# A decoder layer on one core: two batches prepared at a time, masked queries placed by transfers, contexts transposed on TensorE

### Which function is being tuned?

```python
x = x + self_attention(layernorm(x), W_qkv, b_qkv, W_out, b_out)      # 16 heads of 8 channels
x = x + cross_attention(layernorm(x), ctx_768, Wq, Wkv, Wproj, bproj) # 16 heads of 64, softmax over 1500 rows
x = x + expert_ffn(layernorm(x), ...)                                 # 8 experts, each takes its top 112 of 896 tokens

# self_attention: q, k, v = split(x @ W_qkv + b_qkv)
#   attn = softmax(q @ k.T) / sqrt(128); out = (attn @ v) @ W_out + b_out
# cross_attention: softmax((x @ Wq) @ (ctx @ Wk).T / 8) @ (ctx @ Wv) @ Wproj + bproj
```

### Which lines change?

Self attention and query folding work on a pair of batches: 56 rows of each stand in 64-row halves of 128 partitions, so one instruction of most steps serves both batches. The self-attention scores go from f32 to three f16 products (high and low parts). The masked queries `qblk` are no longer written by VectorE in one masked multiply; ScalarE and VectorE write `qs`, and 32 transfers a pair copy it head by head into a zeroed `qblk`. The folded queries come in four steps of four heads. The context transposes move from DMA to TensorE (24 transposes of 125x96 f16 a batch, steps `c0`, `c1`, `c2`), and ScalarE copies them out; ScalarE also adds the biases of q and k. The bias of v is folded into the output bias. Steps are spread anew over the half-chunks, in tables for even and odd batches.

```diff
-            def turn_context(b):
-                sp.wait_ge(cslo_ready, 2 * (b + 1))
...
-                for k in range(2):
-                    sp.dma_start_transpose(cT[b % 3][:, k, :, :], cs[b % 3][:, k, :, :].rearrange("p c e -> p (c e)")
-                                           ).then_inc(turned[b % 3], 16)
+            def place_queries(q):
+                sp.wait_ge(qkv_ready, q + 1)
...
+                for k in range(H):
+                    c = slice(k * DH, (k + 1) * DH)
+                    for a in range(2):
+                        sp.dma_start(qblk[c, a, :, k, :], qs[c, a, :, 0:N]).then_inc(q_placed, 16)
...
+            for b in range(B - 2):
+                if b % 2 == 0:
+                    place_queries(b // 2 + 1)
                 sp.wait_ge(cslo_ready, 2 * (b + 1))
+                load_context(b % 2, b + 2)
...
+PE_STEPS = [{'c1': (0, 'a'), 'c2': (2, 'a'), 'xT': (3, 'b'), 'qkv': (4, 'b'), 'S0': (9, 'b'), 'S1': (10, 'b'), 'PT0': (14, 'b'), 'PT1': (16, 'a'), 'PV': (17, 'b'), 'aoT': (18, 'b'), 'y': (19, 'b'), 'c0': (23, 'a')}, {'c1': (1, 'a'), 'c2': (3, 'a'), 'x1T': (0, 'b'), 'q0': (2, 'b'), 'q1': (5, 'a'), 'q2': (7, 'a'), 'q3': (14, 'b'), 'c0': (21, 'b')}]
+ACT_STEPS = [{'c1': 0, 'c2': 1, 'xT': 3, 'qkv': 4, 'exp': 13, 'cs': 13, 'PT0': 14, 'PT1': 16, 'aoT': 18, 'c0': 23}, {'c1': 1, 'c2': 3, 'x1T': 0, 'q0': 2, 'q1': 4, 'q2': 7, 'q3': 14, 'cs': 12, 'c0': 21}]
+DVE_STEPS = [{'stats1': 1, 'norm1': 1, 'qkv': 5, 'S0': 9, 'S1': 11, 'cs0': 17, 'cs1': 15, 'PV': 17, 'y': 20, 'norm2': 23}, {'x1T': 0, 'q0': 2, 'q1': 5, 'q2': 10, 'q3': 14, 'cs0': 13, 'cs1': 16}]
...
-                    for t in range(TILES):
-                        ins = pe.matmul(m[:, t * N:(t + 1) * N], q[:, t * P:(t + 1) * P], kT[:, :],
-                                        start=True, stop=True)
+                elif name in ("S0", "S1"):
+                    h = int(name[1])
+                    pe.wait_ge(q_placed, 2 * H * 16 * (q + 1))
...
+                        pe.matmul(o, hi[:, rows], kT[0][:, keys], start=True, stop=False)
+                        pe.matmul(o, hi[:, rows], kT[1][:, keys], start=False, stop=False)
+                        ins = pe.matmul(o, lo[:, rows], kT[0][:, keys], start=False, stop=True)
...
+                elif name in ("c0", "c1", "c2"):
...
+                    for j in range(GB):
+                        for a in range(2):
+                            ins = pe.transpose(m16[0:E, a, j, 0:KP], cs[q % 3][0:KP, a, GB * k + j, 0:E],
+                                               ident16[0:KP, 0:KP])
...
-                    for k in range(H // 2):
+                    for k in range(QH):
-                        pe.matmul(o, Mhi[:, first + k, :], x1Thi[:, :], start=True, stop=False)
+                        pe.matmul(o, Mhi[:, first + k, :], x1Thi[:, :, 0:N], start=True, stop=False)
...
+                elif name in ("c0", "c1", "c2"):          # ScalarE
+                    copy(cT[q % 2][0:E, :, k * GB:(k + 1) * GB, 0:KP], ...).then_inc(cT_ready, 1)
...
-                    dve.scalar_tensor_tensor(qblk[:, :, :], bc(m[:, 0:N], [C, H, N], 1), bq[:, 0:1],
-                                             bc(headmask[:, :], [C, H, N], 2), ALU.add, ALU.mult)
+                    act.activation(qs[:, 0, :, :].rearrange("c b n -> c (b n)"), m[:, 0:P], ACT.Identity, bias=bq[:, 0:1])
+                    act.activation(kT[0][:, :], m[:, P:2 * P], ACT.Identity, bias=bk[:, 0:1])
```

More of the change, by code:

```diff
@@ L55, in decoder_layer @@
     HALF = T // 2
+    PAIRS = B // 2
+    SLOT = 64
+    QG = 4
+    QH = H // QG
     ctx = ExitStack()
@@ L140, in decoder_layer @@
[L140 to L149, removed]
+        xin = early("xin", [P, PAIRS, C])
+        st = [early(f"st{k}", [P, 6]) for k in range(2)]
@@ new lines, in decoder_layer @@
+        mv = [early(f"mv{k}", [P, 2]) for k in range(2)]
+        ve = [early(f"ve{k}", [P, 1]) for k in range(2)]
+        rs = [early(f"rs{k}", [P, 1]) for k in range(2)]
+        xn = [early(f"xn{k}", [P, C]) for k in range(2)]
+        xT = early("xT", [C, P])
+        kT = [early(f"kT{k}", [C, P], F16) for k in range(2)]
+        qs = early("qs", [C, 2, 2, SLOT], F16)
+        v = early("v", [P, H, 2, DH + 1])
+        qblk = early("qblk", [C, 2, 2, H, N], F16)
+        es = early("es", [P, TILES, 2, N])
@@ L152, in decoder_layer @@
+        ep = early("ep", [P, TILES, 2, SLOT])
+        amax = early("amax", [P, 2, TILES])
+        arec = early("arec", [N, H, 2])
+        aT = early("aT", [P, ROWS])
+        ao = early("ao", [P, C])
+        aoT = early("aoT", [C, P])
+        x1Thi = early("x1Thi", [C, 2, SLOT], F16)
+        x1Tlo = early("x1Tlo", [C, 2, SLOT], F16)
         cf = [early(f"cf{i}", [KP, KC, E]) for i in range(2)]
-        cs = [early(f"cs{i}", [P, 2, KC, P], F16) for i in range(3)]
-        cT = [early(f"cT{i}", [P, 2, KC, P], F16) for i in range(3)]
@@ L220, in decoder_layer @@
         b2r = sb("b2r", [1, NE, C])
-        ld_x, ld_wq, ld_wkv, ld_qkv, ld_bias, ld_wproj, ld_small, ld_ffn, ld_late = (sem("ld_" + n) for n in (
-            "x", "wq", "wkv", "qkv", "bias", "wproj", "small", "ffn", "late"))
+        ld_x0, ld_x, ld_wq, ld_wkv, ld_qkv, ld_bias, ld_wproj, ld_small, ld_ffn, ld_late = (sem("ld_" + n) for n in (
+            "x0", "x", "wq", "wkv", "qkv", "bias", "wproj", "small", "ffn", "late"))
         ld_ctx = [sem("ld_ctx0"), sem("ld_ctx1")]
-        turned = [sem(f"turned{i}") for i in range(3)]
+        cT_ready = sem("cT_ready")
         stored = sem("stored")
@@ L247, in decoder_layer @@
         ones_ready = sem("ones_ready")
+        bvb_ready = sem("bvb_ready")
+        q_placed, v_ready, bias_full, bias_ready = (sem(n) for n in (
+            "q_placed", "v_ready", "bias_full", "bias_ready"))
+        pads_ready = sem("pads_ready")
         mx_full, mx_done, nmax_ready, mxT_full, mxT_ready = (sem(n) for n in (
@@ L254, in decoder_layer @@
         f_pe, f_dve, f_act, f_pool = (sem(n) for n in ("f_pe", "f_dve", "f_act", "f_pool"))
-        def count(p, h, per, off):
-            return p * (2 * per) + (h * per + off)
         def wait(eng, s, val):
[L263 to L272, removed]
+            if val > 0:
+                eng.wait_ge(s, val)
@@ new lines, in decoder_layer @@
+        FIRST = ["xT", "qkv", "S0", "S1", "PT0", "PT1"]
+        SECOND = ["PV", "aoT", "y", "x1T", "q0", "q1", "q2", "q3"]
+        ORDER = [[(n, 0) for n in FIRST] + [("c0", 0), ("c1", 0), ("c2", 0), ("c0", 1)],
+                 [(n, q) for q in range(PAIRS) for n in SECOND]]
+        for b in range(B):
+            if b + 1 < B:
+                ORDER[0] += [("c1", b + 1), ("c2", b + 1)]
+            if b % 2 == 0 and b < B - 2:
+                ORDER[0] += [(n, b // 2 + 1) for n in FIRST]
+            if b + 2 < B:
+                ORDER[0] += [("c0", b + 2)]
@@ L273, in decoder_layer @@
+        PLACE = {use: (k, n) for k in range(2) for n, use in enumerate(ORDER[k])}
+        READ = {"xT": (xT_ready, 1, 1), "qkv": (qkv_ready, 1, 1), "S0": (es_ready, 2, 1), "S1": (es_ready, 2, 2),
                 "PT0": (aT_ready, 2, 1), "PT1": (aT_ready, 2, 2), "PV": (ao_ready, 1, 1),
                 "aoT": (aoT_ready, 1, 1), "y": (x1_ready, 1, 1), "x1T": (x1Tlo_ready, 1, 1),
[L275 to L298, removed]
@@ L301, in decoder_layer @@
[L301 to L310, removed]
+                "q0": (qlo_ready, QG, 1), "q1": (qlo_ready, QG, 2), "q2": (qlo_ready, QG, 3),
+                "q3": (qlo_ready, QG, 4), "c0": (cT_ready, GROUPS, 1), "c1": (cT_ready, GROUPS, 2),
@@ new lines, in decoder_layer @@
+        TURN = [[20, 21], [20, 21]]
+        assert all(sum(m) == NMAX and len(m) == CHUNKS for m in MAXIMA)
+        PE_STEPS = [{'c1': (0, 'a'), 'c2': (2, 'a'), 'xT': (3, 'b'), 'qkv': (4, 'b'), 'S0': (9, 'b'), 'S1': (10, 'b'), 'PT0': (14, 'b'), 'PT1': (16, 'a'), 'PV': (17, 'b'), 'aoT': (18, 'b'), 'y': (19, 'b'), 'c0': (23, 'a')}, {'c1': (1, 'a'), 'c2': (3, 'a'), 'x1T': (0, 'b'), 'q0': (2, 'b'), 'q1': (5, 'a'), 'q2': (7, 'a'), 'q3': (14, 'b'), 'c0': (21, 'b')}]
+        ACT_STEPS = [{'c1': 0, 'c2': 1, 'xT': 3, 'qkv': 4, 'exp': 13, 'cs': 13, 'PT0': 14, 'PT1': 16, 'aoT': 18, 'c0': 23}, {'c1': 1, 'c2': 3, 'x1T': 0, 'q0': 2, 'q1': 4, 'q2': 7, 'q3': 14, 'cs': 12, 'c0': 21}]
@@ new lines, in decoder_layer, with due @@
+        DVE_STEPS = [{'stats1': 1, 'norm1': 1, 'qkv': 5, 'S0': 9, 'S1': 11, 'cs0': 17, 'cs1': 15, 'PV': 17, 'y': 20, 'norm2': 23}, {'x1T': 0, 'q0': 2, 'q1': 5, 'q2': 10, 'q3': 14, 'cs0': 13, 'cs1': 16}]
+        def due(steps, b, place):
+            for name, at in steps[b % 2].items():
+                if at == place:
+                    if name in ("c1", "c2"):
+                        if b + 1 < B:
+                            yield name, b + 1
+                    elif b + 2 < B:
+                        yield name, b + 2 if name in ("c0", "cs", "cs0", "cs1") else b // 2 + 1
@@ L312, in chunk, with wait_low, mx_bank @@
+        def wait_low(eng, b, i):
```

(301 more changed lines are left out.)

436 lines of the change are left out of this document (192 added, 244 removed).

### What does the profiler show before the change?

How to read it: one execution, slowest core, us unless ns; L and a number is a source line. 1 busy time by engine, 2 the same in 40 slices (tenths; PEclk the granted TensorE clock), 3 DMA queues, 4 the chain that set the end, 5 groups by cost and what they waited for, 6 DMA issues and landing times.

```text
span 813.4 us, 20265 instructions
## 1 busy us (share of the span) xinstructions
PE 765.5 (94%) x8253; PEld 583.2 (72%) x8253; DVE 619.9 (76%) x1263; ACT 495.4 (61%) x1028; POOL 53.9 (7%) x114
## 2 busy tenths in 40 slices
PE   5998999999999999999999999999999999996797
PEld 4764777777777777777777777777777767644586
DVE  3355979797979797979797979797979796428833
ACT  2323777777777777777777777777777778504141
POOL 3000000001010101010101010101010000002300
PEclk9999999999999999999999999999999999998599
DMA  6302081203030303020202030302020200010000
GB/s 175 79 3 66 2 220 57 69 1 69 2 69 2 69 2 69 2 69 2 69 1 69 2 69 2 69 2 69 2 40 2 40 2 2 4 27 1 1 1 24
DMA packets 59667, 30.96 MB, mean 38 GB/s; under 512 B 50959, under 2 KB 55303, under 8 KB 59480
## 3 DMA queue, kind: packets, MB, share of 16 engines
q1 hardware_dynamic: 58796, 29.53, 15.7%
q10 hardware_dynamic: 780, 0.15, 0.1%
HBM read 16.16 MB, written 0.46 MB: 20 GB/s over the span
## 4 chain that ended last, share of the span: by engine, by line
PE 83%; DVE 13%; issue 1%; DMA 1%; ACT 1%; POOL 0%; SPq 0%; DVEq 0%
PE bank L596 9%; PE bank L575 9%; PE bank L597 8%; PE bank L598 8%; PE bank L615 7%; PE bank L617 6%; PE bank L616 6%; DVE mx L1189 5%; PE bank L543 3%; PE bank L533 3%; PE bank L786 3%; PE bank L626 2%; PE bank L539 2%; DVE plo L1203 2%; PE bank L562 1%; PE bank L561 1%
## 5 line engine op out<-in xcount | busy, mean ns | idle before, releaser
L999 ACT ACTIVATE prob<-bank 125x512 f32<-125x512 f32 (+1 forms) x384 | 208.9, 544 | 157.6 <-PE bank L598 153.4
L1203 DVE TENSOR_TENSOR plo<-prob,phi 125x512 f16<-125x512 f32 (+1 forms) x384 | 236.2, 617 | 69.1 <-ACT phi L1001 66.0
L1189 DVE TENSOR_REDUCE mx<-bank 128x1 f32<-128x500 f32 x336 | 217.8, 673 | 9.8 <-PE bank L575 7.9
L1001 ACT ACTIVATE phi<-bank 125x512 f16<-125x512 f32 (+1 forms) x384 | 207.1, 539 | 0.0
L615 PE MATMUL bank<-cs,phi 125*128 125x97 f16 x1344 | 204.9, 208 | 1.0 <-DVE plo L1203 0.5
L617 PE MATMUL bank<-cs,plo 125*128 125x97 f16 x1344 | 203.7, 207 | 0.0
L616 PE MATMUL bank<-cs,phi 125*128 125x96 f16 x1344 | 203.1, 206 | 0.0
L616 PEld LDWEIGHTS bank<-cs,phi 125*128 125x128 f16 x1344 | 131.6, 98 | 34.1 <-issue 0.3
L615 PEld LDWEIGHTS bank<-cs,phi 125*128 125x128 f16 x1344 | 131.7, 98 | 26.2 <-DVE plo L1203 3.8
L596 PE MATMUL bank<-qhi,cT 97*125 97x512 f16 (+1 forms) x384 | 142.4, 371 | 0.6 <-ACT qhi L938 0.4
L597 PE MATMUL bank<-qlo,cT 96*125 96x512 f16 (+1 forms) x384 | 136.8, 356 | 0.0
(11 more groups left out here) (198 smaller groups left out, 989.9 us busy)
## 6 DMA issues: line engine op xcount, KB each, us to landing
cf<-in_ctx SPq DMA_DIRECT2D x16, 562.5 KB
fc<-in_L_ffn_fc2s SPq DMA_DIRECT2D x1, 2048.0 KB, 17.5
wkv<-in_L_xattn_Wkv SPq DMA_DIRECT2D x1, 768.0 KB, 9.3
wq<-in_L_xattn_Wq SPq DMA_DIRECT2D x1, 512.0 KB, 6.5
wproj<-in_L_xattn_Wproj SPq DMA_DIRECT2D x1, 512.0 KB, 19.1
cT<-cs SPq DMA_TRANSPOSE x32, 4.1
xin<-in_x SPq DMA_DIRECT2D x1, 448.0 KB
x1p<-x SPq DMA_DIRECT2D x2, 224.0 KB
```

Source lines behind the costliest of these rows:

```text
L999: act.activation(prob[i % 3][:, 0:HW[g]], src, ACT.Exp).then_inc(prob_ready, 1)
L1001: act.activation(phi[i % 3][:, 0:HW[g]], src, ACT.Exp).then_inc(phi_ready, 1)
L1189: dve.tensor_reduce(mx[:, j // GROUPS, j % GROUPS:j % GROUPS + 1], mx_bank(h, j)[:, 0:GW], X, ALU.max).then_inc(mx_done, 1)
L1203: dve.tensor_tensor(plo[i % 3][:, 0:HW[g]], prob[i % 3][:, 0:HW[g]], phi[i % 3][:, 0:HW[g]], ALU.subtract).then_inc(plo_ready, 1)
```

### How fast was the old version?

| what | value |
|---|---|
| median of 3 runs | 817.6 us |
| the profiled execution's own time | 815.12 us |
| its span | 813.4 us |
| TensorE (PE) busy over the span | 765.5 us, 94% |
| VectorE (DVE) busy | 619.9 us, 76% |
| ScalarE (ACT) busy | 495.4 us, 61% |
| PE busy in the stretch 242 to 288 us, of 46 us | 45.14 us |
| DVE and ACT busy in that stretch | 39.00 and 32.92 us |
| mean granted clock of TensorE, share of full speed | 0.982 |
| smaller issue-to-landing times of DMA, `out<-res` | 2.7 us |

### What was predicted before the run?

TensorE was taken to set the loop's pace: 817.6 us, less 52 for work leaving the loop, plus 33 for waits on the transfers, gives about 798 us. Range 765 to 832; faster 0.6, within 0.5% 0.1, slower 0.3.

### Did it help?

Slower: a run takes 16.4% more time than it did.

The changed kernel takes 950.94 us (median of 4 runs, 950.11 to 951.59) against 816.73 us of the kernel before (4 runs, 814.24 to 819.15): 1.164 times as long, 95% interval 1.1605 to 1.1681. The profiled execution's span is 949.3 us, 135.9 more than the 813.4 of before.

A forecast was written before the change was run, and what follows sets the result against it.

The forecast's parts named there:

- TensorE sets the pace, so less work on it shortens the loop: Loop: TensorE, busy 45.14 of 46 us, sets the pace; the loop shortens by what leaves its list, absent new waits.
- 52 us leave the loop: Loop: 10.9 us of TensorE work leaves per pair, 2.6 us and gaps come; net 7.5 us over seven pairs.
- saving of 2.2 us for the scores: Self-attention scores per pair: two f32 runs of 3.23 us become 84 f16 products of about 4.2 us.
- Transfers wait 4.7 us a pair, 33 in all: Before S0 in the loop: 32 transfers need about 12 us, about 7 are available; TensorE idles 4.7 a pair.
- The distance from the queries to S0: Loop tables: S0 comes only some 4.5 half-chunks, about 7 us, after the queries.
- the landing: After the 32 issues of 9.3 us, some 2.5 us for the transfers to land, about 12 us together.
- The prediction's rival for a slower kernel: Placing: each issue costs 0.47 us, placing takes 17 us, the context load comes late; about 840 us; slower 0.3.
- The head stays about even: Head, before the loop: about even, with one preparation less but a later S.
- ScalarE has room for the context copies: Loop: ScalarE gains six copies a pair of about 1.1 us but has room.

### Why was the prediction wrong?

The forecast was 798 us, faster, range 765 to 832; the kernel takes 951 us, 134 more than before. The main cause of the slowdown is TensorE's wait for the masked queries: the 32 small transfers a pair are issued one after the other from SyncE's queue, 0.73 us each, and TensorE idles 20.6 us in each of seven pairs, 144 us of the loop. With those transfers left out of the loop the kernel took 789.99 us.

- **TensorE sets the pace, so less work on it shortens the loop.** Right. Without the transfers a pair took 75.8 us where two batches had taken 81.3, and TensorE was busy 39.0 to 39.4 us of each 40.
- **52 us leave the loop.** Right in kind, too large: the loop without transfers was 40.8 us shorter. The f32 prices came from the head, where 14 score products took 3.23 us and 32 `PV` products 3.15; in the loop of the kernel before the same runs took 1.67 and 1.81 us. It also counted 84 new score products a pair where there are 42 (7 tiles, 3 products, 2 batches); there the dear f32 price and the double count cancelled, so that its saving of 2.2 us for the scores came out about right by luck. With 1.8 for `PV`, 2.1 for the scores, 2.0 for the folded queries, 0.8 for seven f32 transposes at 0.11 and, by estimate, some 1 for the small steps, less 2.6 for the context transposes, the loop's own rows give 5.1 us a pair, near the measured 5.5.
- **Transfers wait 4.7 us a pair, 33 in all.** This is the step that failed. The place was right: the first self-attention scores, S0, wait for masked queries that 32 transfers bring one after the other. Three sizes in it were off. An issue was priced at 0.29 us, the cheapest in the trace, which one transfer from device memory had taken; these take 0.73, so that 32 take 23.3 us and not 9.3. The trace of before held a price of the same kind that was not used: two transfers within the core's memory, `x1p<-x`, took 1.88 us to issue, 0.94 each. The distance from the queries to S0 was put at about 7 us, 4.5 half-chunks of the mean 1.7 us (which make 7.6); in the changed kernel TensorE had only three half-chunks left, of 1.3 us each, and was through in 3.9 us. Only the landing, put at 2.5 us, came out smaller: 1.2 us after the last issue's end. Placing and landing take 24.5 us, less 3.9, and the wait is 20.6. The prediction's rival for a slower kernel had the right mechanism too, but took 0.47 us an issue, the price of loads at the start, and stopped at 840 us.
- **Nothing was said of the clock.** In the wait TensorE's granted clock falls from 2.4 to 1.2 GHz and some 6 us of work behind it run at that. With TensorE kept busy by idle products in the wait, the transfers in place, the kernel took 934.83 us: the clock's share is 16 us.
- **The head stays about even.** It did not: 85.9 us for 70.2 to the first score product, since the 32 transfers of the first pair hold the head up as well. With 16 transfers of twice the size a pair it was 74.3, and with masked multiplies on VectorE in their place 71.4.
- **ScalarE has room for the context copies.** Right: they cost 48.4 us over the span, and without transfers the loop still shortened.

The sum of the parts: -40.8 for the work, +144 for seven waits, +16 for the clock, +15.7 in the head make 135 us, where 135.9 were measured in the spans.

The rows of the kernel before that these corrections rest on, the two f32 runs in the loop and the two transfers within the core's memory (start us, length us):

```profile
172.65 1.67 PE L533 MATMUL bank<-kT,qblk 128*128 128x56 f32 x14
185.89 1.81 PE L543 MATMUL bank<-v,aT 56*56 56x9 f32 x32
709.83 1.88 SPq L401 DMA_DIRECT2D x1p<-x  x2
```

The Trainium skill, DMA: Bandwidth & Descriptors, section "Anatomy of one DMA — SWDGE (gpsimd) path", puts some 50 ns on the dispatch of one DMA and most of its fixed 2 us on completion, for transfers issued from GpSimd. For transfers from SyncE the trace shows the reverse weights in a run of many: 0.73 us for each issue, 1.2 us once at the end. The same page, section "Issuing engines are not separate DMA queues", calls the sequencer's time usually small relative to the DMA itself; for these 1.8 KB transfers it was nearly the whole cost, 23.3 of the 24.5 us from ready queries to the first score product.

The transfers moved work off VectorE, and giving it back shows what that work costs there. With four masked multiplies (4.1 us) in one piece the kernel took 815.83 us, the time of before; one by one behind four half-chunks, 800.27 us, 0.983 times the kernel before. There a pair still took 3.4 us more than the 75.8 without any placing, and 2.4 of them are waits of TensorE for VectorE. Whether later scores or GpSimd could save them was not tried.

### What carries over to other kernels?

Price many small transfers by the issue on their queue, with issues of the same kind in the trace and not with the cheapest, and compare the run of issues with the distance in time between producer and consumer in that very stretch, not with the mean step. Here half as many transfers of twice the size halved the run of issues, from 23.3 to 11.65 us. On TensorE, which set the pace here, a stall was paid twice: 20.6 us of wait, and 2.3 us for the work behind it at the lower clock. Take prices for work in a loop from rows of the loop.

### What did the runs show of the hardware that was not expected?

An issue from SyncE's queue of a transfer within the core's memory took 0.69 us (0.73 from one to the next) with 8 partitions and two or four runs of 112 bytes each; the issues of 0.29 to 0.47 us in the trace of before were all loads from device memory or stores to it. What sets the length of an issue is not shown: other loads there took 0.6 us and more. One line's instructions over the whole span of the changed kernel (minimum, median and maximum in ns):

```profile
L418 SPq DMA_DIRECT2D qblk<-qs x256: 685/686/851, 14.7 to 716.0; - x128
```

In the head of the kernel before, the f32 score products ran at half the pace of the loop (3.23 us for 14 against 1.67), though the granted clock in the profile's rows is 1.00 there. Its f16 products stood 0.08 us apart at 42 us and 0.045 in the loop. The products that weigh the context stood 0.08 us apart in the same kernel at 74 us, where the row again says 1.00; in the changed kernel they stand 0.08 us apart at 424 us, where the granted clock is 0.50, and 0.04 at 399 us, where it is 1.00. By the spacing the head ran at 1.2 GHz; the rows of the clock do not show it. The Trainium skill, TensorE: Matmul & The Clock Gate, section "Seeing it yourself", warns that clock records on trn2 have been seen to be unreliable, and here the spacing of the products agrees with that warning.
